# Local attention, Mamba and expert stages of a two-layer kernel: merged score products, split latent keys, transposed output, diagonal-block decays, negated keys

### Which function is being tuned?

```python
xn = layernorm(x)                                    # x: 16 x 256 x 128, float32
s = latent_attention(xn)                             # 16 heads of 8; k, v from a latent of 32
g = silu(local_ffn(xn))                              # 2 layers, below
x = x + s * g
xn = layernorm(x)
s = xn + mamba2(xn)                                  # below
g = silu(moe(xn))                                    # 8 experts, the 2 best per sequence
return x + s * g

# local_ffn: 8 heads of 64, window 64: a query sees its own window and the one before
q, k = rotary_xpos(l2norm(q) * qs, l2norm(k) * ksc)
sim = where(mask, -inf, einsum('bhwid,bhwjd->bhwij', q * 8, k))
x = x + (softmax(sim) @ v) @ wo                      # then layernorm and a gated MLP

# mamba2: the scan over 256 tokens, 4 heads of 64, state of 128
S = dA_t * S + xdt_t * B_t;  y_t = S @ C_t
y = (y + D * xh) * silu(z)
y = y * rsqrt(mean(y * y) + 1e-5) * norm_w
return y @ out_proj_w.T

# moe
gates = softmax over the top 2 of (mean over tokens of xn) @ gate_w.T + gate_b
return sum_e gates[:, e] * gelu(xn @ expert_w[e].T + expert_b[e])
```

### Which lines change?

- Local scores: for the second half of the queries, the two 64-row products of one key half each become one product with 128 keys; the band mask follows the new order of keys, and the copy of V that the product with the probabilities reads has its halves swapped.
- Negated keys: the factors that scale the keys are -1, so the scores come out negated; the reduction takes the minimum, which is the bias of the exponential, and the exponential has scale -1. The small instruction that negated the maxima is gone, and each of a pair's four exponentials waits for its own reduction alone.
- Latent attention: the latent is computed twice, in partitions 0 and 64, and the four products for the keys read the two copies in turn.
- Decays: the products that spread the decays over the partitions had a broadcast column as weights and the identity as moving operand, four for two heads. Now a diagonal block is built for two heads (one block on VectorE, three on GpSimd), and one product of 512 columns with weights of ones spreads it.
- The weights of the states are written in place.
- Experts: VectorE mixes sequence 0 only; GpSimd mixes sequence 1, a product and an addition for each expert.
- Output: the output product comes out with features in the partitions; the sums of squares are spread to all partitions by the product; the norm, the gate and the residual are applied there, and then two transposes for each sequence and a copy by ScalarE give the rows. The transposes of the gate and of the sum are gone.
- C_STEPS and MERGE have a new order.

```diff
--- before.py
+++ after.py
...
@@ -139,14 +139,15 @@
 
 QUAD = [step for step in A_STEPS if step[0] == "a_max" or step[0] == "a_exp" and step[1] < GROUPS]
 C_STEPS = [
-    ("c_dt", 0), ("c_expert", 0), ("c_expert", 1), ("c_dt", 1), ("c_conv", 0), ("c_conv", 1), ("c_conv_bc",),
-    ("c_decay", 0), ("c_expert", 2), ("c_decay", 1), ("c_z",), ("c_mix", 0), ("c_rows",), ("c_mix", 1),
-    ("c_weight", 0), ("c_weight", 1), ("c_mix", 2), ("c_weight", 2), ("c_weight", 3), ("c_decay", 2), ("c_decay", 3),
-    ("c_weight", 4), ("c_expert", 3), ("c_state", 0), ("c_state", 1), ("c_state", 2), ("c_state", 3), ("c_mix", 3),
-    ("c_expert", 4), ("c_y", 0), ("c_mix", 4), ("c_y", 1), ("c_expert", 5), ("c_state", 4), ("c_state", 5),
-    ("c_mix", 5), ("c_weight", 5), ("c_expert", 6), ("c_mix", 6), ("c_state", 6), ("c_state", 7), ("c_mix", 7),
-    ("c_squares", 0), ("c_expert", 7), ("c_out", 0), ("c_squares", 1), ("c_gate",), ("c_out", 1), ("c_weight", 6),
-    ("c_end", 0), ("c_end", 1), ("c_rstd",), ("c_weight", 7),
+    ("c_dt", 0), ("c_expert", 0), ("c_expert", 1), ("c_dt", 1), ("c_conv", 0), ("c_conv", 1), ("c_diag", 0),
+    ("c_conv_bc",), ("c_diag", 1), ("c_diag", 2), ("c_diag", 3), ("c_mix", 0), ("c_z",), ("c_decay", 0), ("c_mix", 1),
+    ("c_expert", 2), ("c_expert", 3), ("c_decay", 1), ("c_rows",), ("c_weight", 0), ("c_mix", 2), ("c_decay", 2),
+    ("c_mix", 3), ("c_weight", 1), ("c_weight", 2), ("c_expert", 4), ("c_expert", 5), ("c_decay", 3), ("c_weight", 3),
+    ("c_weight", 4), ("c_state", 0), ("c_y", 0), ("c_mix", 4), ("c_state", 1), ("c_expert", 6), ("c_state", 2),
+    ("c_weight", 5), ("c_weight", 6), ("c_state", 3), ("c_state", 4), ("c_expert", 7), ("c_state", 5), ("c_state", 6),
+    ("c_state", 7), ("c_squares", 0), ("c_weight", 7), ("c_out", 0), ("c_mix", 5), ("c_rstd", 0), ("c_y", 1),
+    ("c_squares", 1), ("c_mix", 6), ("c_mix", 7), ("c_gate",), ("c_out", 1), ("c_rstd", 1), ("c_end", 0),
+    ("c_end", 1),
 ]
...
@@ -154,8 +155,8 @@
 
 NWARM = 24
 MERGE = (
-    "ww0w1a1w01wa010aaw01a00wa11w01011ww1a10wa0a101a10101a0w1010a11wa0w1w01a010a10w1a0a11w001ww10a010a0ww"
-    "01a10100a101a00a10a10awc1w010w01"
+    "ww00waww1100a110a1a11a001www10w0ww1ww10ww0a10aw110a1aww011a01a010a11a01w10a10a101a001aw1001ww10a1a00"
+    "aw0010a1010a10a10a01010ac010101w"
 )
...
@@ -499,8 +498,7 @@
                 for j in range(2):
                     each(slice(0, 128), slice(0, 128), slice(0, 128), slice(0, 128), j)
 
-                    each(slice(0, 64), slice(128, 192), slice(128, 192), slice(128, 192), j)
-                    each(slice(0, 64), slice(128, 192), slice(64, 128), slice(192, 256), j)
+                    each(slice(0, 64), slice(128, 192), slice(64, 192), slice(128, 256), j)
                     each(slice(64, 128), slice(192, 256), slice(128, 256), slice(128, 256), j)
...
@@ -607,12 +605,13 @@
                 pe.wait_ge(S["latent"], 1)
                 for a in range(PLANES):
                     pe.wait_ge(S["a_q"], a + 1)
-                    mm(quad[:, a * 512:a * 512 + 512], wt("wk", LATENT + 1)[:, a * 128:a * 128 + 128], lat,
+                    rows = slice(64 * (a % 2), 64 * (a % 2) + 64)
+                    mm(quad[:, a * 512:a * 512 + 512], wt("wk")[rows, a * 128:a * 128 + 128], lat[rows, :],
                        start=True, stop=True).then_inc(S["a_k_filled"], 1)
                 pe.wait_ge(*bank_free("a_v"))
                 t, full = bank_to_fill("a_v")
                 for j in range(NT):
-                    m = mm(t[:, j * 128:j * 128 + 128], lat[:, j * 128:j * 128 + 128], wt("wv", LATENT + 1),
+                    m = mm(t[:, j * 128:j * 128 + 128], lat[0:64, j * 128:j * 128 + 128], wt("wv", 64),
                            start=True, stop=True)
                 m.then_inc(full, 1)
...
@@ -804,15 +803,13 @@
             def c_decay(k):
 
                 if k == 0:
-                    pe.wait_ge(S["dA"], 1)
+                    pe.wait_ge(S["diag"], 1)
+                else:
+                    pe.wait_ge(S["diag_pool"], k)
                 pe.wait_ge(*bank_free(("m_dA", k)))
                 t, full = bank_to_fill(("m_dA", k))
-                for a in range(2):
-                    bb, h = (2 * k + a) // MH, (2 * k + a) % MH
-                    for i in range(2):
-                        m = mm(t[:, a * SEQ + i * 128:a * SEQ + i * 128 + 128],
-                               dt_dA[:, 2 * bb + i, h:h + 1].to_broadcast([128, 128]), ident, start=True, stop=True)
-                m.then_inc(full, 1)
+                mm(t[:, :], ONE.to_broadcast([128, 128]), diag[:, k, :, :, :].rearrange("p h i t -> p (h i t)"),
+                   start=True, stop=True).then_inc(full, 1)
 
             def c_state(n):
 
@@ -823,8 +820,8 @@
                 pe.wait_ge(S[weights_by(n)], weights_done(n, weights_by(n)))
                 lo, j = 64 * (h % 2), h // 2
                 o = MAXB[bb][lo:lo + 64, j * SEQ:j * SEQ + SEQ]
-                mm(o, xd[:, 2 * bb, h, :], wgt[bb][:, h, 0:256], start=True, stop=False)
-                mm(o[:, 128:256], xd[:, 2 * bb + 1, h, :], wgt[bb][:, h, 256:384], start=False,
+                mm(o, xd[:, 2 * bb, h, :], dec[bb][:, h, 0:256], start=True, stop=False)
+                mm(o[:, 128:256], xd[:, 2 * bb + 1, h, :], dec[bb][:, h, 256:384], start=False,
                    stop=True).then_inc(S["weights_used"], 1)
...
-            def c_gate():
-
-                pe.wait_ge(S["c_silu"], 1)
-                pe.wait_ge(*bank_free("gateT"))
-                t, full = bank_to_fill("gateT")
-                for j in range(NT):
-                    m = pe.transpose(t[:, j * 128:j * 128 + 128], gate_c[:, j * 128:j * 128 + 128], ident)
+            def c_squares(bb):
+
+                pe.wait_ge(S["y_squared"], bb + 1)
+                pe.wait_ge(*bank_free(("m_ss", bb)))
+                t, full = bank_to_fill(("m_ss", bb))
+                for j in range(2):
+                    m = mm(t[:, 0:SEQ], wt("mean"), ysq[:, j, bb, :], start=(j == 0), stop=(j == 1))
                 m.then_inc(full, 1)
 
-            def c_squares(bb):
-
-                if bb == 0:
-                    return
-                pe.wait_ge(*bank_free("m_ss"))
-                t, full = bank_to_fill("m_ss")
-                for i in range(NT):
-                    pe.wait_ge(S["y_squared"], i // 2 + 1)
-                    for j in range(2):
-                        m = mm(t[:, i:i + 1], ysq[:, j, i // 2, i % 2 * 128:i % 2 * 128 + 128], wt("mean")[:, 0:1],
-                               start=(j == 0), stop=(j == 1))
+            def c_out(b):
+
+                pe.wait_ge(S["y_gated"], b + 1)
+                for j in range(2):
+                    m = mm(EXPB[b][:, 0:SEQ], outp[:, j, :], ym[:, j, b, :], start=(j == 0), stop=(j == 1))
+                m.then_inc(S["m_out"], 1)
+
+            def c_end(b):
+
+                pe.wait_ge(S["out_T"], 3 * (b + 1))
+                pe.wait_ge(*bank_free(("outT", b)))
+                t, full = bank_to_fill(("outT", b))
+                for j in range(2):
+                    m = pe.transpose(t[:, j * 128:j * 128 + 128], out_T[:, tokens(b)][:, j * 128:j * 128 + 128], ident)
                 m.then_inc(full, 1)
-
-            def c_end(b):
-                if b == 0:
-
-                    pe.wait_ge(S["c_sum"], 1)
-                    pe.wait_ge(*bank_free("sumT"))
-                    t, full = bank_to_fill("sumT")
-                    for j in range(NT):
-                        m = pe.transpose(t[:, j * 128:j * 128 + 128], c_sum[:, j * 128:j * 128 + 128], ident)
-                    m.then_inc(full, 1)
-
-            def c_out(b):
-
-                pe.wait_ge(S["y_gated"], b + 1)
-                for i in range(2):
-                    for j in range(2):
-                        m = mm(EXPB[b][:, i * 128:i * 128 + 128], ym[:, j, b, i * 128:i * 128 + 128],
-                               outp[:, j, :], start=(j == 0), stop=(j == 1))
-                m.then_inc(S["m_out"], 1)
...
@@ -994,10 +975,10 @@
             def f_exps(l, b, s):
 
                 log_exp()
-                act.wait_ge(S["f_negmax", b], 5 * (l * FP + s + 1))
                 for i in range(4):
+                    act.wait_ge(S["f_negmax", b], 4 * (l * FP + s) + i + 1)
                     P = pair(MS, b, s)[:, i * 128:i * 128 + 128]
-                    m = A(P, P, ACT.Exp, bias=pair_rows(fnm, b, s)[:, i:i + 1],
+                    m = A(P, P, ACT.Exp, scale=-1.0, bias=pair_rows(fnm, b, s)[:, i:i + 1],
                           accum_out=pair_rows(fsum, b, s)[:, i:i + 1])
                 m.then_inc(S["f_exp", b], 1)
...
+            def c_diag(k):
+
+                if k == 0:
+                    log_exp()
+                    act.wait_ge(S["dt_a"], 1)
+                    A(dt_dA, dt_dA, ACT.Exp).then_inc(S["dA"], 1)
+
             def c_conv_bc():
 
-                log_exp()
-                act.wait_ge(S["dt_a"], 1)
```

(153 more changed lines are left out.)

19 lines of the change are left out of this document (9 added, 10 removed).

### Where does the old version spend its time?

How to read it: one execution, slowest core, us unless ns; L and a number is a source line. 1 busy time by engine, 2 the same in 40 slices (tenths; PEclk the granted TensorE clock), 3 DMA queues, 4 the chain that set the end, 5 groups by cost and what they waited for, 6 DMA issues and landing times.

```text
span 219.0 us, 4330 instructions; the slowest of 8 cores (216.2 to 219.0 us)
## 1 busy us (share of the span) xinstructions
PE 196.1 (90%) x1500; PEld 128.3 (59%) x1500; DVE 148.8 (68%) x429; ACT 125.9 (58%) x290; POOL 47.3 (22%) x53
## 2 busy tenths in 40 slices
PE   5999999976969999999998997799998999999862
PEld 2656555545747686775654665576585544474551
DVE  2594956676687387887875655546576379989963
ACT  3246305339946558557559949845477684963380
POOL 2037150003343000124424302341000000035100
PEclk9999859995899999999999999999999999999975
DMA  6942499610000000212410200000000000000001
GB/s 132 301 187 96 148 331 299 203 36 0 3 0 6 1 0 3 96 40 102 119 75 10 49 3 3 0 3 1 1 3 0 0 0 0 0 0 3 3 0 48
DMA packets 5157, 12.63 MB, mean 58 GB/s; under 512 B 880, under 2 KB 1424, under 8 KB 4880
## 3 DMA queue, kind: packets, MB, share of 16 engines
q1 hardware_dynamic: 5136, 12.36, 18.0%
HBM read 6.82 MB, written 0.26 MB: 32 GB/s over the span
## 4 chain that ended last, share of the span: by engine, by line
PE 59%; DVE 25%; issue 6%; DMA 3%; ACT 3%; POOL 1%; SPq 1%; DVEq 1%; ACTq 0%
DVE MS L1295 5%; PE bank L582 5%; PE quad L636 4%; PE bank L414 4%; PE bank L673 4%; PE bank L479 3%; PE bank L555 3%; DMA MS<-tables 3%; PE bank L494 3%; PE quad L658 3%; DVE heads L1585 3%; PE bank L436 3%; PE bank L437 3%; PE bank L512 2%; DVE nmax L1392 2%
## 5 line engine op out<-in xcount | busy, mean ns | idle before, releaser
L1635 POOL TENSOR_TENSOR QK<-QK,swapped 128x512 f32<-128x512 f32 x16 | 20.4, 1288 | 53.4 <-DMA swapped<-sines 53.4
L1000 ACT ACTIVATE MS<-MS,fnm 128x128 f32<-128x128 f32 x64 | 24.9, 390 | 9.4 <-DVE fnm L1303 8.6
L1661 POOL TENSOR_TENSOR MS<-MS,frs 128x512 f32<-128x512 f32 x16 | 16.7, 1041 | 53.7 <-DVE frs L1306 53.7
L1295 DVE CUSTOM_DVE_ANT_0 MS<-bank,W,qn 128x128 f32<-128x128 f32 x64 | 18.6, 348 | 9.3 <-PE bank L494 7.9
L1392 DVE TENSOR_REDUCE nmax<-quad 128x4 f32<-128x1024 f32 x16 | 18.8, 1219 | 3.2 <-PE quad L636 3.0
L962 ACT ACTIVATE squares<-bank 128x512 f32<-128x512 f32 x16 | 9.6, 598 | 17.5 <-DVE sines L1262 17.3
L1073 ACT ACTIVATE PT<-quad 128x1024 f32<-128x1024 f32 x16 | 15.5, 1017 | 4.4 <-PE quad L658 3.8
L494 PE MATMUL bank<-QK 64*64 64x64 f32 (+2 forms) x256 | 14.6, 285 | 3.2 <-DVEq L1302 3.2
L414 PE MATMUL bank<-W 128*128 128x256 f32 x48 | 15.8, 427 | 1.3 <-ACTq L965 0.8
L494 PEld LDWEIGHTS bank<-QK 64*64 64x64 f32 (+1 forms) x256 | 10.6, 156 | 8.0 <-issue 5.5
L512 PE MATMUL bank<-W,MS 128*128 128x128 f32 x64 | 11.0, 297 | 4.4 <-DVEq L1302 1.8
(11 more groups left out here) (217 smaller groups left out, 426.9 us busy)
## 6 DMA issues: line engine op xcount, KB each, us to landing
swapped<-sines SPq DMA_DIRECT2D x32, 128.0 KB, 2.1
W<-w SPq DMA_DIRECT2D x1, 1562.0 KB, 15.6
W<-w SPq DMA_DIRECT2D x1, 1561.5 KB, 9.6
V<-V SPq DMA_DIRECT2D x8, 128.0 KB, 2.4
W<-w SPq DMA_DIRECT2D x1, 793.5 KB, 4.8
W<-w SPq DMA_DIRECT2D x1, 594.5 KB, 9.7
W<-w SPq DMA_DIRECT2D x1, 544.0 KB, 8.7
W<-w SPq DMA_DIRECT2D x2, 256.0 KB, 6.6
```

Source lines behind the costliest of these rows:

```text
L1000: m = A(P, P, ACT.Exp, bias=pair_rows(fnm, b, s)[:, i:i + 1], accum_out=pair_rows(fsum, b, s)[:, i:i + 1])
L1295: dve.tensor_tensor_reduce(pair(MS, b, s)[:, c], t[:, a:a + 128], wt("band")[:, i % 2 * 128:i % 2 * 128 + 128], qn[:, 2 * b + i % 2, h:h + ...
L1635: gp.tensor_tensor(QK[:, p, :, tokens(b)], QK[:, p, :, tokens(b)], swapped[:, b, k % NSIN, :, :], ALU.add)\
L1661: gp.tensor_tensor(P, P, pair_rows(frs, b, s - 1).unsqueeze(2).to_broadcast([128, 4, 128]), ALU.mult)\
```

### How long did it take before?

| | |
|---|---|
| time, median of three runs (us) | 220.76 |
| profiled execution: time, span (us) | 220.79, 219.0 |
| TensorE (PE) busy | 196.1 us, 90% |
| VectorE (DVE) busy | 148.8 us, 68% |
| ScalarE (ACT) busy | 125.9 us, 58% |
| GpSimd (POOL) busy | 47.3 us, 22% |
| chain that ended last | PE 59%, DVE 25%, issue 6%, DMA 3%, ACT 3% |
| busy in 185 to 205 us, of 20 | DVE 18.5, PE 18.8, ACT 12.4, POOL 6.2 |

### What did the forecast say?

TensorE was taken to end most waits up to about 170 us, then VectorE to 211 us. Sum: 220.8 - 2.5 (last stage) - 1.2 (scores) - 1.3 (hops, latent keys) = 215.8 us, range 211.5 to 220.0.

### Faster or slower?

Faster: a run takes 2.6% less time than it did.

The changed kernel takes 215.16 us (median), the kernel before 220.61 us in the same comparison: a ratio of 0.974, 95% interval 0.971 to 0.978, so faster by 2.6%. Some executions run in a slower state, with one or both dies at a lower clock (235.65 us of the changed kernel, clock 0.85 to 0.86 on its slow die); the medians here hold them, the ratios leave them out. The profiled execution after took 215.03 us with a span of 213.2 us.

The account below looks back on a forecast made before the run.

Parts of the forecast that it names:

- the last stage: Convolutions, scans, mixing and gating, mostly on VectorE: half the mixing moves to GpSimd, net gain 2.5 us.
- fewer score products: First two thirds: a quarter fewer products in a 14.6 us group; 3.65 us at most, half taken, 1.2 us on the path.
- shorter hops and the latent keys: Reductions without the negation, each exponential behind its own reduction, some hops shorter; with the latent keys 1.3 us gained.
- the merge order: The new MERGE order was put at plus or minus 2 us, without a sign and outside the sum.
- 4.0 us of mixing: Last stage: fourteen mixing steps behind the first expert, busy 8.0 us on VectorE; half of that was to go.
- the diagonal block: Last stage: one block for the decays newly built on VectorE, put at 0.7 us of added work.
- a lump of 0.8 us for GpSimd: Last stage: taken back because VectorE's mixing runs slower beside GpSimd, whose work grows to some 20 us.
- The tail behind the last gate: From the end of the gate's activation to the kernel's end, 7.8 us: about the same, nothing counted.
- The way to the other side: GpSimd finishes mixing last and doubles VectorE's steps; the merge order loses what the scores give: about 222 us.

### Why the total came out as predicted and its terms did not

The prediction said 215.8 us, as the sum of three gains: 2.5 us in the last stage, 1.2 us from fewer score products, 1.3 us from shorter hops and the latent keys, with the merge order as plus or minus 2 us. Measured were 215.16 us against 220.61 us before, a gain of 5.5 us. The total held by luck, because errors in opposite directions cancelled; two of the three terms fell, and the third was far too small.

**The main cause.** The gain was made in the local layers and the latent attention. Their end came at 161.5 us instead of 167.7 us (mean of the cores), 6.2 us earlier; everything behind it gave back about 0.8 us on average. Three parts of the change carry it, each measured by putting that part alone back into the changed kernel:

| part put back | time (us) | loss (us) |
|---|---|---|
| negating instruction and the joint wait of a pair's exponentials | 219.71 | 3.9 |
| the old merge order | 217.74 | 2.5 |
| all latent keys in one half of the rows | 217.03 | 1.7 |
| score products split again | 215.07 | none |
| both sequences mixed on VectorE | 215.97 | none that can be told |

Each loss is the difference of the ratios to the kernel before, measured side by side, times 220.61 us. The largest is the hop between VectorE and ScalarE in local attention. With the negation, the first exponential of the first pair starts 1.41 us after the first reduction; without it and with a wait for its own reduction alone, 0.39 us after. ScalarE's waits for these values between 30 and 165 us fall from 7.9 to 3.8 us on one core. Some 2.6 us of the 3.9 us show on the six cores whose clock held at 50 us in the run with the negation back; the slowest core there is one of two whose clock also fell at 50 us. On the first pair about 0.8 of the 1.02 us are the joint wait and 0.2 us the instruction; for the whole kernel the two were not separated.

The three losses sum to 8.1 us, more than the 5.5 us that were gained, so they are not shares of it: a part is worth more with the others in place. The merge order shows it outright. In the kernel before, the new order alone made it slower, 223.36 against 220.78 us; in the changed kernel it is worth 2.5 us. The clock has a hand in both numbers: with the new order alone only the six cores whose clock fell before 60 us are late (218.3 to 221.4 us; the other two end at 215.2 and 216.1 us), and with the old order in the changed kernel the clock falls between 45 and 55 us on all eight cores.

**The last stage: the step that failed.** The prediction let VectorE lose 4.0 us of mixing and took 1.5 us back for the diagonal block and for GpSimd beside it, so 2.5 us net. Measured from the decays' exponential to the last gate: 26.57 us before, 26.29 us after, a gain of 0.3 us. That is no more than the stretch grew (to 26.6 to 26.7 us) when the negation alone was put back, a change outside it. The fourteen mixing steps behind the first expert were busy for 8.0 us, and the seven that stay for 5.0 us: 3.0 us went, not 4.0, since four of them went from 478 to 797 ns; the first expert's step adds 0.3 us. The diagonal block cost 0.7 us, as said. The two weights built beside GpSimd went from 546 to 1222 ns each, 1.35 us in all, and the gating steps from 691 to 848 ns, 0.3 us: terms that the sum had only in a lump of 0.8 us for GpSimd. VectorE's busy time fell by only 0.9 us, and 0.6 us of that became idle time. The error was to charge GpSimd's effect as one lump instead of to every VectorE step that would overlap with GpSimd's 20 us. The trace before had shown a pair of mixing steps at 2.00 us beside 2.13 us of GpSimd's products and at 0.87 us without them. With the mixing put back on VectorE the rope steps and the weights took 478 and 552 ns again; of the gating steps one, beside GpSimd's weights, still took 0.97 us and the other 0.69 us. The other parts of this stage (its new order, the diagonal blocks, the transposed output) were not taken out one at a time. The trace shows one more limit of the stage: at its end the gate waits for a table load on ScalarE (203.41 to 204.69 us) that follows the gating, and no longer for the mixing, so the mixing's last steps (to 204.35 us) were off the path by then, by 0.3 us.

The Trainium skill's page "GPSIMD Engine Reference", section "Key points", says that GpSimd shares its SBUF interfaces with VectorE and contends with VectorE instructions that have two SBUF inputs. The traces agree for the mixing and the weights, which read two SBUF tensors, while the scans that read a bank of PSUM stayed at 0.67 us beside the same GpSimd work.

**The scores: a term that was nothing.** The prediction took a group of 14.6 us of score products and let half of the quarter that was saved count. With the products split again the kernel took 215.07 us, and a step took 1.70 us instead of 1.67 us. The columns, not the number of products, set the time here, and they had stayed the same; the prediction noted that and charged the products all the same. The 14.6 us themselves came from a core whose clock had fallen in part of that work: eight steps of 1.70 us are 13.6 us.

**Hops and latent keys: right mechanism, size too small.** 1.3 us was forecast for both; put back, they cost 3.9 and 1.7 us. The latent keys alone were 3.70 us of TensorE's time on the path before and 1.99 us after. The Trainium skill's page "TensorEngine Tiling (Array Packing)", section "Overview", gives up to 2x for a contract dimension of at most 64 rows; the rows here show 3.70 / 1.99 = 1.86x.

**The merge order.** Forecast as plus or minus 2 us, measured as 2.5 us of gain in this kernel. The prediction could not have signed it from the rows, and neither could a trial of the order alone.

**The tail behind the last gate.** It was counted as unchanged, and was: 8.4 us before and 8.5 us after, though its steps are other ones.

**The way to the other side**, with GpSimd as the last to finish and VectorE's steps doubled beside it (222 us), came in half. The steps did slow, some to more than double, but GpSimd ended 0.3 us before VectorE, and the slowing cost only what the move had saved.

**The clock.** It carries a part of the gain, and the cores of one kernel differ by its falls. Before, every core fell to 0.50 (1.2 GHz) for about 7 us near 50 us; TensorE had just stood idle for 3.23 us, up to 47.7 us on one core. Four of the eight cores fell to that level between 26 and 34 us as well (0.57 to 0.75 in windows of 5 us), with TensorE busy without a gap; they reached the first residual at 73.2 to 73.6 us instead of 70.9 to 71.4 us and ended at 218.3 to 219.0 us instead of 216.2 to 216.5 us. After the change neither fall shows. New ones of some 3.4 us come between 130 and 140 us on six cores and between 160 and 170 us on five: the one core with neither ended at 210.6 us, the three with one at 211.5 to 211.8 us, the four with both at 212.3 to 213.2 us.

With useless products in the idle time of the kernel before, the fall near 50 us was gone on seven of eight cores, and the time stayed, 220.87 against 221.05 us, because on six of the eight cores a fall came between 54 and 69 us instead. On the two cores without one, the stretch from the first scores to the first residual took 28.6 us, against 29.1 to 29.9 us before; so that fall cost 0.5 to 1.3 us. (With the negation put back into the changed kernel it came on two cores, and these reached the first residual 1.1 to 2.6 us behind the others.) An estimate from these rows: the quick core's 216.2 us less 1.2 us for this fall is 215.0 us, the kernel before with its clock held; after, the core without a fall ended at 210.6 us. So about 4.4 us of the gain do not come from the clock, and the slowest core (219.0 to 213.2 us) gained some 1.4 us more because its falls after cost less.

### What carries over to other kernels?

In a chain that hands a pair's work from engine to engine, count the time from the first producer's start to the first consumer's start (here 1.41 us, then 0.39 us): a joint wait for four results, with a tiny instruction behind it, costs far more than the instruction's 0.17 us. Work that moves to GpSimd is to be charged to each VectorE step that will run beside it and reads two tensors from SBUF, not as a lump. Parts of a change that lean on one another are measured by taking each out of the finished kernel: the order that alone lost 2.4 us was worth 2.5 us with the rest in place. A total that stays the same does not show that a fall of the clock costs nothing: look whether another fall came in its place, and compare the stretch on cores that have none.

### What did the runs show of the hardware that was not expected?

- VectorE steps with two inputs in SBUF, beside GpSimd's products: mixing 478 to 797 ns, weights 546 to 1222 ns, and back to 478 and 552 ns when GpSimd's mixing was taken away.
- A fall of the granted clock to 0.50 for about 7 us cost 0.5 to 1.3 us (29.1 to 29.9 us against 28.6 us for the same stretch). When the idle time ahead of it was filled with useless products, six of the eight cores fell between 54 and 69 us instead, and the time stayed at 220.87 against 221.05 us. A fall some twenty us earlier, on four cores, cost about 2.4 us: they ended at 218.7 us on average, the other four at 216.3 us.
- That earlier fall, between 25 and 35 us, came with TensorE busy without a gap in the kernel before, with and without the useless products (four cores each), and in the kernel before with the new order (five cores); all three have the old latent products of 33 rows. In the changed kernel with the old order it came on five cores, with TensorE busy for 3.3 to 3.9 of the 5 us from 25 to 30 us. In the kernels with the new order and latent products of 64 rows it came on none, whether these took 1.99 or 3.70 us. Why is open.
